# Routing and experts of a graph layer: four parts instead of three, with most supertiles routed beside the expert slots

## The diff under test

The parts have 1, 2, 2 and 2 supertiles, so 21 + 35 + 35 + 35 = 126 slots. In front of the slot loop stand supertiles 0 and 1 whole, and supertile 2 up to its normalised rows; its transposes, router products and picks, and the whole of supertiles 3 to 6, stand in the slot loop, 12 steps for each supertile. Before, only the last supertile and the last picks of the one ahead of it stood there. The experts' weights are issued by SyncE after the regrouping of supertiles 0 and 1, not by ScalarE ahead of it. The pacing of the scatters is gone, the ranks of part 0 have a PSUM bank of their own, and the slots' experts are read 16 at a time instead of 8.

```diff
-    PARTS = ((0, 2), (2, 5), (5, 7))
+    PARTS = ((0, 1), (1, 3), (3, 5), (5, 7))
     SLOTS = [(2 * TS * P * (b - a) + NE * (P - 1)) // P for a, b in PARTS]
...
-        LATE_ST = NS - 1
-        AT = {"elu": 0, "x2": 1, "stats": 2, "sd": 3, "rstd": 4, "max": 5, "y": 5, "lexp": 6, "turn": 6, "top": 7, "copy": 7, "logits": 8,
-              "add": 9, "max6": 16, "lexp6": 17, "top6": 18, "rank": 20, "slots": 21}
+
+        BESIDE = range(2, NS)
+        AT = {"avg": -3, "low": -1, "elu": 0, "x2": 1, "stats": 2, "sd": 3, "rstd": 4, "y": 5, "turn": 6, "max": 10, "add": 10,
+              "lexp": 11, "top": 12, "rank": 14, "slots": 15}
+
+        def when(st, name):
+
+            return 12 * (st - BESIDE[0]) - 6 + AT[name]
...
         for t in range(PARTS[0][0] * TS, PARTS[0][1] * TS):
-            MERGE[SLOT0[1] + 27 + t * 3 // 2] = t
+            MERGE[SLOT0[2] + 21 + t] = t
         for t in range(PARTS[1][0] * TS, PARTS[1][1] * TS):
-            MERGE[SLOT0[2] + 9 + (t - PARTS[1][0] * TS) * 5 // 4] = t
+            MERGE[SLOT0[2] + 29 + (t - PARTS[1][0] * TS) * 8 // 7] = t
+        for t in range(PARTS[2][0] * TS, PARTS[2][1] * TS):
+            MERGE[SLOT0[3] + 10 + (t - PARTS[2][0] * TS) * 8 // 7] = t
...
-        def pace(p, n):
-
-            return (0, n * 7 // 10, SLOTS[0] - 5 + n)[p]
...
             dve.wait_ge(s_fill, 16 * len(PARTS))
             did(dve.memset(expert[:, :], 0))
-            average(0)
-            for st in range(NS - 1):
+            for st in range(2):
+                average(st)
                 elu(st)
                 residual(st)
                 moments(st)
-                average(st + 1)
                 scales(st)
-                if st:
-                    most(st - 1)
-                    best(st - 1)
-                    for p in range(len(PARTS) - 1):
-                        if PARTS[p][1] == st:
-                            ranks(p)
+            most(0)
+            best(0)
+            ranks(0)
+            average(2)
+            elu(2)
+            residual(2)
+            moments(2)
+            scales(2)
+            most(1)
+            best(1)
...
+                    if s == when(st, "slots"):
+                        for p in range(1, len(PARTS)):
+                            if PARTS[p][1] == st + 1:
+                                ranks(p)
...
-            for e in range(NE):
-                act.dma_start(w1_s[:, e, :, :], w1[e].rearrange("(k p) f -> p k f", p=P)).then_inc(s_ew, 16)
-                act.dma_start(w2_s[:, e, :, :], w2[e].rearrange("(k p) f -> p k f", p=P)).then_inc(s_ew, 16)
...
                     for c in range(2):
-                        begun = pace(p, 2 * (t - a * TS) + c)
-                        if begun:
-                            pool.wait_ge(s_sTp, begun)
                         pool.indirect_dma_start(slots_d[p], bass.IndirectOffsetOnAxis(ap=slot_i[:, t, c:c + 1], axis=0),
...
+            for st in range(5):
                 for q in range(QW):
-                    for h in range(HD):
-                        w0 = st * WST + q * TS
-                        sp.dma_start(moved[st % 2][q * WN:(q + 1) * WN, h * TS * AW:(h + 1) * TS * AW],
-                                     acc[h * WN:(h + 1) * WN, w0:w0 + TS, :].rearrange("p t c -> p (t c)")).then_inc(s_perm[st % 2], 16)
+                    regroup(st, q)
+                if st == 1:
+                    for e in range(NE):
+                        sp.dma_start(w1_s[:, e, :, :], w1[e].rearrange("(k p) f -> p k f", p=P)).then_inc(s_ew, 16)
+                        sp.dma_start(w2_s[:, e, :, :], w2[e].rearrange("(k p) f -> p k f", p=P)).then_inc(s_ew, 16)
```

More of the change, by code:

```diff
@@ L355, in gps_layer @@
         slot_f = tail(T * 2).rearrange("p (t c) -> p t c", t=T)
-        expert = tail(-(-NSLOT // 8) * 8, I32)
+        expert = tail(-(-NSLOT // 16) * 16, I32)
         rank_e = tail(5 * NE).rearrange("p (a e) -> p a e", a=5)
@@ L484, in stores_before, with rank_bank @@
             return 16 * len(range(q, j, len(slot_o)))
-        LATE_ST = NS - 1
-        AT = {"elu": 0, "x2": 1, "stats": 2, "sd": 3, "rstd": 4, "max": 5, "y": 5, "lexp": 6, "turn": 6, "top": 7, "copy": 7, "logits": 8,
-              "add": 9, "max6": 16, "lexp6": 17, "top6": 18, "rank": 20, "slots": 21}
+        BESIDE = range(2, NS)
[3 more added lines that the diff above has]
+            return 12 * (st - BESIDE[0]) - 6 + AT[name]
         MERGE = {}
         for t in range(PARTS[0][0] * TS, PARTS[0][1] * TS):
-            MERGE[SLOT0[1] + 27 + t * 3 // 2] = t
+            MERGE[SLOT0[2] + 21 + t] = t
         for t in range(PARTS[1][0] * TS, PARTS[1][1] * TS):
-            MERGE[SLOT0[2] + 9 + (t - PARTS[1][0] * TS) * 5 // 4] = t
+            MERGE[SLOT0[2] + 29 + (t - PARTS[1][0] * TS) * 8 // 7] = t
+        for t in range(PARTS[2][0] * TS, PARTS[2][1] * TS):
+            MERGE[SLOT0[3] + 10 + (t - PARTS[2][0] * TS) * 8 // 7] = t
         LAG = 4
-        assert max(MERGE) < NSLOT + LAG and len(MERGE) == PARTS[1][1] * TS and NS == 7
-        def pace(p, n):
-            return (0, n * 7 // 10, SLOTS[0] - 5 + n)[p]
+        assert max(MERGE) < NSLOT + LAG and len(MERGE) == PARTS[2][1] * TS and NS == 7
+        def rank_bank(p):
+            return 7 if p else 5
         def merged_by(s):
@@ L517, in experts_of @@
             return nc.values_load_multi_w_load_instructions(
-                expert[0:1, j:j + 8], engines=[eng.engine], min_val=0, max_val=NE - 1,
+                expert[0:1, j:j + 16], engines=[eng.engine], min_val=0, max_val=NE - 1,
                 skip_runtime_bounds_check_because="DVE clamps the expert to NE - 1 where it works the table out, and the rest of the row is zero")[1]
@@ L925, in average, with divided @@
             def average(st):
+                divided(st)
+                shifted(st)
+            def divided(st):
                 dve.wait_ge(s_perm[st % 2], 16 * QW * HD * (st // 2 + 1))
@@ L930, in average, with shifted @@
                 did(dve.tensor_tensor(gnn_rows(st).rearrange("p t (h d) -> p h t d", h=HD), got[:, :, :, 0:C], bcast(dn[1], 3, C), ALU.mult))
+            def shifted(st):
                 both = gnn_rows(st).rearrange("p t (h d) -> p (t h) d", h=HD)
@@ L1000, in ranks @@
                 count, ints, need, ends, first = [rank_e[:, k_, :] for k_ in range(5)]
+                bank = rank_bank(p)
                 dve.wait_ge(s_rank, p + 1)
-                did(dve.tensor_copy(total, ps[:, 7, 256:256 + w_].rearrange("p (t e) -> p e t", e=NE)))
+                did(dve.tensor_copy(total, ps[:, bank, 256:256 + w_].rearrange("p (t e) -> p e t", e=NE)))
                 did(dve.tensor_tensor_scan(summed, ones[:, 0:1].broadcast_to([P, w_]), every, 0.0, ALU.mult, ALU.add))
@@ L1012, in ranks @@
                 did(dve.scalar_tensor_tensor(out=first, in0=first, scalar=float(P), in1=total[:, :, 0], op0=ALU.mult, op1=ALU.subtract))
-                did(dve.tensor_tensor(place, ps[:, 7, 0:w_].rearrange("p (t e) -> p t e", e=NE), total.rearrange("p e t -> p t e"), ALU.add), ("ranked", p))
+                did(dve.tensor_tensor(place, ps[:, bank, 0:w_].rearrange("p (t e) -> p t e", e=NE), total.rearrange("p e t -> p t e"), ALU.add), ("ranked", p))
                 did(dve.tensor_tensor(place, place, bcast(first, 1, n_), ALU.add))
@@ L1064, in _ @@
             named = {}
-            L = LATE_ST
             dve.wait_ge(s_ew, 32 * NE + 32)
@@ L1069, in _ @@
                     add_b2(s - 4, named[s - 4])
[L1070 to L1091, removed]
+                for st in BESIDE:
+                    if st > BESIDE[0]:
+                        if s == when(st, "avg"):
+                            divided(st)
+                        if s == when(st, "avg") + 1:
+                            shifted(st)
+                        if s == when(st, "elu"):
+                            elu(st)
+                        if s == when(st, "x2"):
+                            residual(st)
+                        if s == when(st, "stats"):
+                            moments(st)
+                        if s == when(st, "rstd"):
+                            scales(st)
+                    if s == when(st, "max"):
+                        most(st)
+                    if s == when(st, "top"):
+                        best(st, 0)
+                    if s == when(st, "top") + 1:
+                        best(st, 1)
+                    if s == when(st, "slots"):
+                        for p in range(1, len(PARTS)):
+                            if PARTS[p][1] == st + 1:
+                                ranks(p)
                 if s in MERGE:
@@ L1094, in _ @@
                 if 1 <= s < NSLOT + 1:
-                    if (s - 1) % 8 == 0:
-                        named.update(zip(range(s - 1, s + 7), experts_of(dve, s - 1)))
+                    if (s - 1) % 16 == 0:
+                        named.update(zip(range(s - 1, s + 15), experts_of(dve, s - 1)))
                     add_b1(s - 1, named[s - 1])
```

(98 more changed lines are left out.)

## The program it belongs to

```python
y = _layernorm(x)
logits = y @ router_w.T
probs = softmax(logits)
rw, re = top_k(probs, 2); rw = rw / max(rw.sum(-1), 1e-12)
for e in range(8):
    h = gelu(y @ w1[e] + b1[e], approximate=False)
    out = out + combine[:, e:e+1] * (h @ w2[e] + b2[e])      # out begins as y
return x + out
```

## The kernel as it stood

| | before |
|---|---|
| median of 3 runs | 3755.73 us (3752.86 to 3757.04) |
| the profiled execution | 3761.74 us |
| its span | 3759.9 us |
| parts, in supertiles | 2, 3, 2 |
| slots | 35 + 49 + 35 = 119 |
| busy PE, DVE, ACT, POOL (GpSimd) | 51%, 55%, 52%, 49% of the span |

### Its profile

One profiled execution on the slowest core, in us unless ns is written; L12 is line 12 of the kernel. 1 busy time (PEld: TensorE's weight loads), 2 busy tenths in 40 slices (PEclk: granted clock), 3 DMA queues, 4 the chain that ended last, 5 costly groups with the idle time before them and its releaser, 6 DMA issues.

```text
span 3759.9 us, 48709 instructions
## 1 busy us (share of the span) xinstructions
PE 1932.4 (51%) x8560; PEld 1606.5 (43%) x8561; DVE 2055.5 (55%) x4630; ACT 1938.3 (52%) x6577; POOL 1859.5 (49%) x1826
## 2 busy tenths in 40 slices
PE   3732361045556565555545455455455448358884
PEld 1311231045445455444434444444444447247663
DVE  8981788345455555544545444444445447664343
ACT  2542141166667666655646555555556558464431
POOL 0047588743444443544446666666666660044433
PEclk8865575555555555555555555555555555559987
DMA  8011111212122212222211111111111110434554
GB/s 262 10 36 39 40 25 48 64 40 57 47 60 52 58 47 57 55 59 58 52 30 23 24 23 24 23 24 24 24 24 23 24 24 2 119 98 150 154 153 140
DMA packets 162143, 215.76 MB, mean 57 GB/s; under 512 B 47363, under 2 KB 117307, under 8 KB 161794
## 3 DMA queue, kind: packets, MB, share of 16 engines
q0 software_dynamic: 60992, 82.75, 11.1%
q1 hardware_dynamic: 93712, 124.09, 10.7%
q10 hardware_dynamic: 7346, 7.92, 0.7%
HBM read 128.60 MB, written 79.49 MB: 55 GB/s over the span
## 4 chain that ended last, share of the span: by engine, by line
issue 27%; another core or an unknown queue 23%; DVE 23%; PE 15%; ACT 5%; DVEq 4%; ACTq 1%; SPq 1%; DMA 1%; POOL 0%; POOLq 0%
DVE ps L866 5%; PE ps L1236 5%; DVE arena L701 4%; DVE big L890 4%; DVE arena L702 3%; PE ps L1312 2%; PE ps L1328 2%; DVEq L511 2%; PE ps L1195 1%; DVEq L890 1%; ACT arena L1498 1%; DVEq L888 1%; PE ps L1320 1%; DVE arena L879 1%
## 5 line engine op out<-in xcount | busy, mean ns | idle before, releaser
L1667 POOL DMA_INDIRECT arena<-gather_table,arena x1612 | 1655.9, 1027 | 1446.0 <-DMA staged_rows<-arena 518.7
L1236 PE MATMUL ps<-arena 128*128 x4784 | 1130.6, 420 | 824.3 <-DVE big L890 372.8
L1236 PEld LDWEIGHTS ps<-arena 128*128 128x128 f32 x4784 | 1057.9, 329 | 908.7 <-issue 907.5
L1498 ACT ACTIVATE arena<-lane,arena 128x32 f32<-128x32 f32 x2392 | 567.7, 315 | 483.5 <-issue 274.6
L890 DVE TENSOR_TENSOR big<-ps,big 128x65 f32 x1196 | 262.3, 219 | 913.3 <-remote 730.4
L866 DVE TENSOR_TENSOR ps<-ps,arena 128x512 f32<-128x512 f32 x598 | 388.0, 695 | 306.9 <-issue 147.0
L1476 ACT ACTIVATE arena<-ps 128x1024 f32<-128x1024 f32 x299 | 305.1, 1020 | 255.9 <-DVE ps L874 165.2
L1226 PE MATMUL ps<-el,pick_w 48*128 x1196 | 203.6, 294 | 392.7 <-issue 368.9
L874 DVE TENSOR_TENSOR ps<-ps,arena 128x1024 f32<-128x1024 f32 x299 | 366.5, 1226 | 26.9 <-remote 26.8
L879 DVE TENSOR_TENSOR arena<-ps,arena 128x1024 f32<-128x1024 f32 x299 | 363.8, 1217 | 6.5 <-issue 3.3
L1487 ACT ACTIVATE arena<-arena 128x2 f32 x1196 | 260.3, 288 | 148.2 <-issue 127.3
(11 more groups left out here) (292 smaller groups left out, 1920.2 us busy)
## 6 DMA issues: line engine op xcount, KB each, us to landing
staged_rows<-arena SPq DMA_DIRECT2D x48, 552.0 KB
arena<-staged_rows SPq DMA_DIRECT2D x48, 552.0 KB
arena<-gather_table,arena POOLq DMA_INDIRECT x1612
arena<-slot_rows SPq DMA_DIRECT2D x119, 128.0 KB
expert_rows<-arena SPq DMA_DIRECT2D x119, 128.0 KB
slot_rows<-ends_w SPq DMA_DIRECT2D x2, 4480.0 KB, 25.8
arena<-big SPq DMA_DIRECT2D x112, 56.9 KB
slot_rows<-ends_w SPq DMA_DIRECT2D x1, 6272.0 KB, 32.9
```

The lines of the kernel that those rows point to most:

```text
L1236: ins = pe.matmul(ps[:, 6 + u % 2, i * AW:i * AW + AW], share_w[u % 4][:, (i * GT + c) * P:(i * GT + c + 1) * P], gat[:, bass.ds(place["ag ...
L1498: ins = act.activation(away[par][:, j, :], lane[:, 0:WN], ACT.Square, bias=loc[par][:, j:j + 1], scale=FAR)
L1667: pool.indirect_dma_start(rows, None, table_d, bass.IndirectOffsetOnAxis(ap=dst_x[:, t:t + 1], axis=0)).then_inc(s_gat[p % LAND], 16)
```

## Expected

It took a serial routing chain, then TensorE, to bound the kernel; 80 earlier start + 4 weights - 16 slots - 35 routing - 3 wait = 30 us off 3755.7, so 3725 us, range 3695 to 3750.

## Measured

Change in run time: +3.2%.

| | before | after |
|---|---|---|
| median | 3754.76 us (8 runs, 3742.31 to 3816.55) | 3875.62 us (8 runs, 3866.63 to 3883.04) |
| the profiled execution's span | 3759.9 us | 3872.4 us |
| first expert product | 3360.5 us | 3282.8 us |
| last start of the same product | 3707.2 us | 3821.8 us |

The ratio is 1.0323, with a 95% interval of 1.0307 to 1.034: 121 us slower, where 30 us faster was forecast; the run of 3816.55 us was a slow one and is left out of the ratio. The slots do begin 78 us earlier than in the earlier trace rows, but the slot loop takes 539 us instead of 347.

A forecast was written before the change was run, and what follows sets the result against it.

The forecast's parts named there:

- the price of the scatters: At part 1's boundary: its 28 scatters take 30 us while 21 slots run, a short wait costing about 3 us.
- 10 us for each further supertile: In the slot loop: about 3.5 more supertiles routed beside the slots cost 10 us each, 35 us in all.
- the strongest way to the other side: In the slot loop: each supertile beside costs the whole 23 us, 80 us in all, ending about 3771 us; slower 0.12.
- 28.6 slots in that first stretch: Kernel before, first 90 us: 28.6 slots alone need 67 us, leaving 23 us for one supertile and the start.
- that DVE and ACT have room: In the slot loop: DVE and ACT have room but run in order and wait for each other, hence 10 us a supertile.
- 84 were forecast: At the slot loop's start: slots begin about 80 us earlier, plus 4 us from the weights' queueing.
- 4 of them for the weights: Before the slots: weights queue behind the first two regroupings, which may give 4 us of that wait's 6.6 us.
- forecast: near 3259: Before the slots: supertile 0's ranking, held behind supertile 1 on DVE, should be done near 3259 us.
- forecast: near 3280: Before the slots: supertile 0's 14 scatters, at 1.09 us, should have landed near 3280 us.
- The 16 us for seven more slots: In the slot loop: four parts round up to 126 slots instead of 119, 7 x 2.33 = 16 us more.
- The end behind the last slot: At the kernel's end: gathers of the last part, two supertiles in both kernels, end it as before.

## Review

### Why the prediction was wrong

**The main cause.** The change takes the pacing off GpSimd's scatters, and while 28 to 42 of these indirect DMAs go out 1.27 us apart, TensorE makes about a third of its progress. With the scatters of parts 1 to 3 left out the kernel took 0.67% more than the kernel before instead of 3.23%: 96 of the 121 us are theirs. The pacing alone, taken out of the kernel before, cost 62 us there. With GpSimd resting after every 4 scatters the changed kernel took 1.15% more than the kernel before. With a quarter of the bytes in each scatter it took 3.15% more than the kernel before, so it is not their bytes.

**The step that failed** was the price of the scatters. The forecast counted them by their own duration ("28 scatters take 30 us while 21 slots run") and gave them a wait of 3 us at the boundary of part 1. No such wait came: TensorE was at the twelfth slot in the run of these scatters, and part 1 begins with the twenty-second. What they cost is what they do to TensorE: under the three runs it started 38, 46 and 54 matmuls in 35.5, 35.5 and 53.1 us, where it starts 3.7 a us between them. The line about the removed pacing was in the diff and had no term in the sum. The kernel before showed the sign too: 15 of GpSimd's indirect DMAs in a row between 3512.9 and 3531.5 us, TensorE down from 5.2 to 2.4 matmuls a us. The forecast passed over it.

**The routing beside the slots was mis-sized.** The forecast took 10 us for each further supertile, 35 us for three and a half, and called 23 us the strongest way to the other side. It was this rival's price that came. With the scatters left out, 58 slots beside four and a half supertiles took 237.9 us, 103 us above their own 135: 23 us each. Against the 24 us that one supertile with the start cost before, that is 79 us more, not 35. (The forecast had 28.6 slots in that first stretch and 23 us; it counted 28 matmuls for the supertile and passed over its 14 transposes, and by their products the slots are 28.) The reason given for the cheap price, that DVE and ACT have room, says little: in the changed kernel, in a stretch with routing beside the slots and no scatters, DVE was busy for 51.8, ACT for 54.2 and TensorE for 64.1 of 91.6 us, none of them full, and yet the rate was 3.6 matmuls a us against 5.2 in the kernel before where nothing was routed beside the slots. Which of the waits in that chain costs how much was not taken apart.

**What held.** The slots began 78 us earlier, where 84 were forecast, 4 of them for the weights. The wait for the first regrouping fell from 6.56 to 1.97 us, by 4.6. The start lies near its forecast partly by luck, as two misses cancel: the ranks were there by 3249.5 us (forecast: near 3259) and the first slots could be loaded at 3273.0 (forecast: near 3280), but their first product came only at 3282.8, ten us on. The 16 us for seven more slots were not measured by themselves. With the scatters left out the stretch after the routing, 68 slots in 201.4 us, 2.96 us each, is close to that of the kernel before, 91 slots in 257.2 us, 2.83 each. The end behind the last slot is unchanged, 52.7 and 50.6 us.

**The sum again,** from the traces: 78 us earlier; a loop of 539.0 us instead of 346.7, of which 99.7 go when the scatters are left out (439.3 us, on another chip) and 92.6 stay; the end 2 us shorter. 192.3 - 77.7 - 2.1 = 112.5 us, the difference of the two profiled spans. Even at the forecast's own price for the scatters, the change would have lost: starting 78 us earlier does not pay 16 us of slots and 79 us of routing.

### What to carry to other kernels

When a change removes a wait that looks like mere pacing, price what the paced engine does to others when it runs free, and look in the trace for any place where it already does: the rate of the bottleneck engine inside such a stretch, against the rate beside it, is the number to take. Moving work from in front of a pipelined loop into it is worth its length in front minus what it adds inside; here one supertile took 19 us in front, at the start, and added 23 inside. Count matmuls in windows rather than wait times when several engines wait for each other in a ring.

### What the hardware showed

Indirect DMAs issued by GpSimd 1.25 to 1.27 us apart slow TensorE, gathers as well as scatters (14 gathers in a row in the kernel before: 2.7 matmuls a us instead of 5.1). In the first 12 us of the three runs TensorE still starts 32, 26 and 36 matmuls, and in the 23.5, 23.5 and 41.1 us behind them 6, 20 and 18. Then the readers of its results are released 4 to 9 us apart, although the matmuls are recorded within 2.4 us. A quarter of the bytes changes nothing (38 and 46 matmuls in both cases); pauses of 1.4 us after every 14 DMAs change nearly nothing (ratio 1.0318); pauses after every 4 scatters, one in 1.7 to 1.8 us on the mean, bring back 78 of 96 us. At one DMA in 2.25 us nothing is lost: 5.2 matmuls a us, and 5.1 without any.

The Trainium skill says on its page "SBUF — State Buffer", under "SBUF: two separate sides", that the engines' ports and the DMA's ports are disjoint: "A DMA cannot be slowed by a compute op, and vice versa." As far as bytes go the runs here agree, since a quarter of them changed nothing. Taken as a rule that DMAs never slow TensorE it does not hold here: TensorE fell to a third under 28 of them, and the measurement decides. Whether it is held up at these ports is not shown. The Trainium skill's page "DMA: Bandwidth & Descriptors" says, under "SWDGE vs HWDGE vs iDMA", that GpSimd writes the descriptors of its DMAs to rings in SBUF and that a descriptor may address a semaphore. That would fit a cost that goes with the number of DMAs or rows and not with their bytes, but no run here shows the path on which TensorE is held up. Whether its matmuls themselves are slow or only their signals, the profile cannot say, since their ends are modelled; whether fewer rows in each DMA would help was not tried.
